# A three-layer decoder block: the coupling net's first layer and its twisted counterpart by three products in place of four

### Which function is being tuned?

```python
def _twist(x):
    o_r, o_i, p_r, p_i = jnp.split(x, 4, axis=-1)
    return jnp.concatenate([p_r, -p_i, -o_r, o_i], axis=-1)
def _coupling_net(h, w1, b1, w2, b2, w3, b3, w4, b4):
    h = _gelu(h @ w1 + b1)
    h = _gelu(h @ w2 + b2)
    h = _gelu(h @ w3 + b3)
    return jax.nn.sigmoid(h @ w4 + b4)
...
out = x
for _ in range(3):
    tf = _coupling_net(out, ...)
    combined = 0.7 * gf + 0.3 * tf        # gf: a net of x's mean over the tokens
    coupling = 0.1 + adaptive_range * (combined - 0.5) * 2.0
    out = out + coupling * _twist(out)
```

### What does the change do?

With W0 and W1 the two row halves of w1, the two products are X0 W0 + X1 W1 and X0 W1 - X1 W0 up to sign. They are now made from three: (X0 + X1) W0, X1 (W1 - W0) and X0 (W1 + W0); the first plus the second is h_a, the first minus the third is h_b. GpSimd makes the difference and the sum of the weights at setup, `cw1_hi` and `cw1_lo` hold three blocks each in place of two and a negated one, VectorE sums X0 and X1 for every sequence and ScalarE and VectorE split the sum; ScalarE copies the shared product into h_b, and VectorE adds and subtracts the others from psum, where ScalarE copied both. Every engine's list of calls is drawn up anew; of these only the start of TensorE's period and GpSimd's setup are shown.

```diff
-        cw1_hi, cw1_lo = sb("cw1_hi", [P, KT, D], F32R), sb("cw1_lo", [P, KT, D], F32R)
+        cw1_hi, cw1_lo = sb("cw1_hi", [P, 3, D], F32R), sb("cw1_lo", [P, 3, D], F32R)
...
-        cw1_mhi, cw1_mlo = sb("cw1_mhi", [P, D], F32R), sb("cw1_mlo", [P, D], F32R)
...
         x2T_hi, x2T_lo = sb("x2T_hi", [P, KT, L], F32R), sb("x2T_lo", [P, KT, L], F32R)
...
             def product3(dst, w_hi, w_lo, x_hi_, x_lo_, x_is_rhs=True):
-                n = 0
-                for k in range(KT):
+                n, last_n = 0, 3 * len(w_hi)
+                for k in range(len(w_hi)):
                     for w_, x_ in ((w_hi[k], x_hi_[k]), (w_lo[k], x_hi_[k]), (w_hi[k], x_lo_[k])):
                         a, b = (w_, x_) if x_is_rhs else (x_, w_)
                         n += 1
-                        t = mm(dst, a, b, start=n == 1, stop=n == 3 * KT)
+                        t = mm(dst, a, b, start=n == 1, stop=n == last_n)
                 return t
 
...
-                                     [x2T_lo[:, k, :] for k in range(KT)])
+                        t = product3(b[:, m * L:(m + 1) * L], [cw1_hi[:, 1, cs]], [cw1_lo[:, 1, cs]], [x2T_hi[:, 1, :]],
+                                     [x2T_lo[:, 1, :]])
                     t.then_inc(p_f, 1)
-                    freed[at] = [(a_f, done + 2), (a_ha, s + 1)]
+                    freed[at] = [(d_ha, s + 1)]
                 elif n == 1:
                     pe.wait_ge(a_f, done + 2)
                     for k in range(KT):
@@ -572,11 +572,24 @@
                 pe.wait_ge(d_x2, 2 * s + 2)
                 for m in range(KT):
                     cs = slice(m * P, (m + 1) * P)
-                    t = product3(banks[b][:, m * L:(m + 1) * L], [cw1_mhi[:, cs], cw1_hi[:, 0, cs]],
-                                 [cw1_mlo[:, cs], cw1_lo[:, 0, cs]], [x2T_hi[:, k, :] for k in range(KT)],
-                                 [x2T_lo[:, k, :] for k in range(KT)])
+                    t = product3(banks[b][:, m * L:(m + 1) * L], [cw1_hi[:, 2, cs]], [cw1_lo[:, 2, cs]], [x2T_hi[:, 0, :]],
+                                 [x2T_lo[:, 0, :]])
                 t.then_inc(p_tw, 1)
-                freed[b] = [(a_hb, s + 1)]
+                freed[b] = [(d_hb, s + 1)]
+
+            def shared_part(s):
+
+                if not live(s):
+                    return
+                b = bank_of["k1", s] = take(ring_m)
+                pe.wait_ge(set_pool, SET_POOL_ALL)
+                pe.wait_ge(d_sl, s + 1)
+                for m in range(KT):
+                    cs = slice(m * P, (m + 1) * P)
+                    t = product3(banks[b][:, m * L:(m + 1) * L], [cw1_hi[:, 0, cs]], [cw1_lo[:, 0, cs]], [x2s_hi[:, :]],
+                                 [x2s_lo[:, :]])
+                t.then_inc(p_k1, 1)
+                freed[b] = [(a_k1, s + 1)]
 
             pe.wait_ge(set_pool, SET_POOL)
             pe.wait_ge(set_dve, 1)
...
                     src = h_pre[:, :, :]
+                elif n == 0:
+                    sc.wait_ge(d_ha, s + 1)
...
 
-            def keep_a(s):
-                if not live(s):
-                    return
-                sc.wait_ge(p_f, FP * s + 2)
-                sc.wait_ge(d_f, FD * (s - 1) + 3)
-                sc.wait_ge(l_tw, 2 * s)
+            def keep_shared(s):
+                if not live(s):
+                    return
+                sc.wait_ge(p_k1, s + 1)
+                sc.wait_ge(d_f, FD * (s - 1) + 6)
                 sc.wait_ge(set_pool, SET_POOL_ALL)
-                act(h_a[:, :, :], banks[bank_of["f", s, 0, 0]].rearrange("p (m t) -> p m t", m=KT), ACT.Copy).then_inc(a_ha, 1)
-
-            def keep_b(s):
-                if not live(s):
-                    return
-                sc.wait_ge(p_tw, s + 1)
-                sc.wait_ge(d_f, FD * (s - 1) + 6)
-                act(h_b[:, :, :], banks[bank_of["tw", s]].rearrange("p (m t) -> p m t", m=KT), ACT.Copy).then_inc(a_hb, 1)
+                act(h_b[:, :, :], banks[bank_of["k1", s]].rearrange("p (m t) -> p m t", m=KT), ACT.Copy).then_inc(a_k1, 1)
+
+            def sum_high(s):
+                if not live(s):
+                    return
+                sc.wait_ge(d_xs, s + 1)
+                sc.wait_ge(p_k1, s)
+                act(x2s_hi[:, :], x2s, ACT.Copy).then_inc(a_sh, 1)
...
+            def x2_sum(s):
+                if not live(s):
+                    return
+                ve.wait_ge(a_f, FA * s + 1)
+                ve.wait_ge(p_k1, s)
+                tt(x2s, x2T[:, 0, :], x2T[:, 1, :], ALU.add).then_inc(d_xs, 1)
+
+            def sum_low(s):
+                if not live(s):
+                    return
+                ve.wait_ge(a_sh, s + 1)
+                tt(x2s_lo[:, :], x2s, x2s_hi[:, :].bitcast(F32), ALU.subtract).then_inc(d_sl, 1)
+
+            def plain_part(s):
+                if not live(s):
+                    return
+                ve.wait_ge(p_f, FP * s + 2)
+                ve.wait_ge(a_k1, s + 1)
+                ve.wait_ge(l_tw, 2 * s)
+                tt(h_a[:, :, :], banks[bank_of["f", s, 0, 0]].rearrange("p (m t) -> p m t", m=KT), h_b[:, :, :],
+                   ALU.add).then_inc(d_ha, 1)
+
+            def cross_part(s):
+                if not live(s):
+                    return
+                ve.wait_ge(p_tw, s + 1)
+                ve.wait_ge(d_ha, s + 1)
+                tt(h_b[:, :, :], h_b[:, :, :], banks[bank_of["tw", s]].rearrange("p (m t) -> p m t", m=KT),
+                   ALU.subtract).then_inc(d_hb, 1)
...
-                e.tensor_copy(cw1_hi[:, :, :], cw1_raw[:, :, :]).then_inc(set_cw, 1)
+                tt(h_b[:, 0, :], cw1_raw[:, 1, :], cw1_raw[:, 0, :], ALU.subtract)
+                tt(h_b[:, 1, :], cw1_raw[:, 1, :], cw1_raw[:, 0, :], ALU.add).then_inc(set_cw, 1)
+                e.tensor_copy(cw1_hi[:, 0, :], cw1_raw[:, 0, :])
                 po.wait_ge(set_cw, 1)
-                tt(cw1_lo[:, :, :], cw1_raw[:, :, :], cw1_hi[:, :, :].bitcast(F32), ALU.subtract).then_inc(set_cw, 1)
-                ts(cw1_mhi[:, :], cw1_hi[:, 1, :].bitcast(F32), -1.0, None, ALU.mult)
+                e.tensor_copy(cw1_hi[:, 1:3, :], h_b[:, :, :]).then_inc(set_cw, 1)
                 po.wait_ge(set_cw, 2)
-                ts(cw1_mlo[:, :], cw1_lo[:, 1, :].bitcast(F32), -1.0, None, ALU.mult).then_inc(set_pool, 1)
+                tt(cw1_lo[:, 0, :], cw1_raw[:, 0, :], cw1_hi[:, 0, :].bitcast(F32), ALU.subtract)
+                tt(cw1_lo[:, 1:3, :], h_b[:, :, :], cw1_hi[:, 1:3, :].bitcast(F32), ALU.subtract).then_inc(set_pool, 1)
...
             po.wait_ge(set_pool, 2)
 
             po.wait_ge(set_dve, 1)
+            weights(0)
             masked(0, 0)
             masked(0, 1)
             masked(0, 2)
+            masked(0, 3)
             times_g(0, 0)
-            masked(0, 3)
             times_g(0, 1)
             times_g(0, 2)
             times_g(0, 3)
...
-    nc = bacc.Bacc("TRN2", target_bir_lowering=False, num_devices=1)
+    nc = bacc.Bacc("TRN2", target_bir_lowering=False, num_devices=1, dynamic_dma_scratch_size=1024)
```

TensorE's period, in part:

```diff
@@ -604,60 +617,61 @@
             k_tile(0, 0)
             q_pair(0, 0)
             k_tile(0, 1)
-            k_tile(0, 2)
+            scores(0, 0, 0)
             xcT(1, 0)
             xcT(1, 1)
-            scores(0, 0, 0)
+            k_tile(0, 2)
             in_z(1, 0)
             scores(0, 0, 1)
             for p in range(2, NSEQ - 1):
                 f, a, m = p - 2, p - 1, p
                 values(f - 1, 1)
+                turn(f, 0)
                 layer(f - 2, 2, 3)
+                in_z(a, 1)
+                cb(a)
+                w_o(f - 1, 0)
                 v_tile(f, 0)
-                cb(a)
-                in_z(a, 1)
-                turn(f, 0)
-                w_o(f - 1, 0)
+                w_o(f - 1, 1)
+                q_pair(f, 1)
+                turn(f, 1)
                 scores(f, 1, 0)
                 scores(f, 1, 1)
-                turn(f, 1)
-                w_o(f - 1, 1)
-                q_pair(f, 1)
-                turn(f, 2)
                 y_pair(a, 0)
                 y_pair(a, 1)
                 y_pair(a, 2)
+                scores(f, 2, 0)
                 y_pair(a, 3)
-                scores(f, 2, 0)
                 bcdt(m)
+                turn(f, 2)
                 k_tile(f, 3)
                 in_x(m, 0)
+                v_tile(f, 1)
                 turn(f, 3)
-                v_tile(f, 1)
                 x2_turn(f - 1)
                 scores(f, 2, 1)
                 scores(f, 3, 0)
                 turn(f, 4)
-                turn(f, 5)
                 mean_square(a)
                 out_proj(a)
+                turn(f, 5)
+                shared_part(f - 1)
+                turn(f, 6)
                 layer(f - 1, 0, 0)
+                ctxT(a)
+                turn(f, 7)
                 v_tile(f, 2)
-                ctxT(a)
                 layer(f - 1, 0, 1)
-                turn(f, 6)
                 glob(f - 1, 0)
-                turn(f, 7)
```

(188 more changed lines are left out.)

794 lines of the change are left out of this document (381 added, 413 removed).

### What does the profiler show before the change?

The page is one execution under the profiler, slowest core; times in us unless marked ns, Lnnn a source line. Parts: engine busy times, 40 slices in busy tenths (PEclk is TensorE's granted clock), DMA queues, the critical chain, the costliest instruction groups (busy, mean ns, idle before and its releaser), DMA issues.

```text
span 3687.5 us, 79359 instructions
## 1 busy us (share of the span) xinstructions
PE 3615.9 (98%) x26880; PEld 3100.3 (84%) x26880; DVE 3158.2 (86%) x7458; ACT 3081.8 (84%) x7558; POOL 1801.5 (49%) x3084
## 2 busy tenths in 40 slices
PE   5999999999999999999999999999999999999997
PEld 4888888888888888888888888888888888888885
DVE  6888888888988888888888889888888888888874
ACT  5788888888888888888888888888888888888874
POOL 3355454454554554554554545545545545545442
PEclk9999999999999999999999999999999999999997
DMA  3212212212112112112122121121121121221210
GB/s 100 59 45 59 61 40 67 60 41 67 52 50 67 51 50 64 52 52 64 37 67 61 40 67 56 45 67 51 50 64 54 50 64 45 59 61 40 67 31 24
DMA packets 312355, 203.27 MB, mean 55 GB/s; under 512 B 55056, under 2 KB 310928, under 8 KB 311952
## 3 DMA queue, kind: packets, MB, share of 16 engines
q1 hardware_dynamic: 311952, 198.20, 18.5%
HBM read 180.17 MB, written 17.96 MB: 54 GB/s over the span
## 4 chain that ended last, share of the span: by engine, by line
PE 96%; ACT 1%; DVE 1%; POOL 1%; issue 0%; POOLq 0%; DVEq 0%; ACTq 0%
PE psum L264 36%; PE psum L466 10%; PE psum L482 9%; PE psum L454 9%; PE psum L361 6%; PE psum L493 6%; PE psum L529 5%; PE psum L349 5%; PE psum L535 2%; PE psum L544 2%; PE psum L333 1%; PE psum L394 1%; PE psum L506 1%; PE psum L323 1%; PE psum L372 1%; PE psum L556 1%
## 5 line engine op out<-in xcount | busy, mean ns | idle before, releaser
L1030 ACT ACTIVATE prob<-psum,nmax 128x376 f32<-128x376 f32 x1024 | 587.2, 580 | 7.7 <-DVE nmax L1743 6.1
L2480 POOL TENSOR_TENSOR Lm<-Lm,G 128x384 f32<-128x384 f32 x512 | 497.8, 1013 | 87.0 <-DVE out_sb L1871 69.2
L466 PE MATMUL psum<-ident,prob 128*128 128x128 f32 (+1 forms) x3072 | 483.0, 276 | 3.5 <-DVE probT L1766 1.2
L1743 DVE TENSOR_REDUCE nmax<-psum 128x2 f32<-128x752 f32 x512 | 473.8, 926 | 7.0 <-PE psum L454 6.7
L466 PEld LDWEIGHTS psum<-ident,prob 128*128 128x128 f32 (+1 forms) x3072 | 355.2, 141 | 66.0 <-issue 46.3
L1508 DVE SCALAR_TENSOR_TENSOR u<-psum,par,u 128x255 f32<-128x255 f32 (+5 forms) x960 | 401.7, 467 | 1.7 <-ACT u L904 0.9
L1040 ACT ACTIVATE probT<-psum 128x384 f32<-128x384 f32 x512 | 253.4, 495 | 168.2 <-PE psum L466 160.8
L264 PE MATMUL psum<-x_hi,w_in_hi 128*128 128x256 f32 (+1 forms) x1152 | 344.7, 299 | 17.2 <-DVE w_in_lo L1899 7.9
L482 PE MATMUL psum<-probT,V 128*64 128x256 f32 (+1 forms) x3072 | 360.5, 383 | 1.0 <-ACT probT L1040 0.7
L264 PE MATMUL psum<-x_hi,w_in_lo 128*128 128x256 f32 (+1 forms) x1152 | 325.4, 282 | 0.0
L264 PE MATMUL psum<-x_lo,w_in_hi 128*128 128x256 f32 (+1 forms) x1152 | 324.6, 282 | 0.0
(11 more groups left out here) (225 smaller groups left out, 11857.1 us busy)
## 6 DMA issues: line engine op xcount, KB each, us to landing
Lm<-cum_row SPq DMA_DIRECT2D x64, 1024.0 KB, 5.1
Lm<-cum_row SPq DMA_DIRECT2D x64, 512.0 KB, 6.5
invT<-inv_row SPq DMA_DIRECT2D x256, 128.0 KB, 3.0
xT_sb<-in_xT SPq DMA_DIRECT2D x64, 256.0 KB, 2.7
x_sb<-in_x SPq DMA_DIRECT2D x64, 256.0 KB, 2.9
result<-out_sb SPq DMA_DIRECT2D x64, 256.0 KB, 2.3
inv_row<-inv_t SPq DMA_DIRECT2D x512, 1.0 KB
ctx_sb<-in_ctx SPq DMA_DIRECT2D x64, 120.0 KB, 2.1
```

The source lines that it names most:

```text
L466: t = tr(banks[b][0:m, j * P:(j + 1) * P], prob[:, r, j0:j0 + m], ident[:, :])
L1030: act(prob[:, r, :], b[:, 0:NK], ACT.Exp, bias=nmax[:, n:n + 1], accum_out=psum_row[:, n:n + 1]).then_inc(a_exp, 1)
L1743: e.tensor_reduce(nmax[:, 2 * n:2 * n + 2], psum[:, b:b + 2, 0:NK], AX.X, ALU.max, negate=True).then_inc(d_max, 1)
L2480: t = tt(Lm[:, h, :], Lm[:, h, :], G[:, :], ALU.mult)
```

### How long did it take before?

| | |
|---|---|
| time, median of 3 | 3687.12 us |
| the profiled execution's own time | 3689.46 us |
| its span, first to last instruction | 3687.5 us |
| PE (TensorE matmul) busy | 3615.9 us, 98%, 26880 matmuls |
| PEld (weight load) | 3100.3 us, 84% |
| DVE (VectorE) | 3158.2 us, 86%, 7458 instructions |
| ACT (ScalarE) | 3081.8 us, 84%, 7558 instructions |
| POOL (GpSimd) | 1801.5 us, 49% |
| mean granted clock of TensorE | 0.994 |
| chain that ended last | PE 96%; ACT 1%; DVE 1%; POOL 1% |

### What was predicted before the run?

The prediction took TensorE to bound the kernel, busy 999.94 us between 1000 and 2000 us. From 3687 us it took 38 for saved matmuls and added 4, about 3652, and predicted 3651 us, range 3636 to 3672.

### Faster or slower?

About level: a run takes 0.2% less time than it did.

| | before | after |
|---|---|---|
| time, median (20 runs each) | 3687.9 us | 3680.03 us |
| ratio after / before | | 0.998, 95% interval 0.9973 to 0.9986 |
| span of the profiled execution | 3687.5 us | 3678.1 us |
| TensorE matmuls | 26880 | 26496 |
| steady period, one sequence to the next | 56.03 us | 55.97 us |

The account below looks back on a forecast made before the run.

Parts of the forecast that it names:

- That no engine makes TensorE wait, so that the order of the calls and the hand-offs cost next to nothing: Steady state: time is the sum of TensorE's issue times if no other engine makes it wait; new orders a few us.
- The saving, 0.6 us a sequence: First layer and twisted counterpart on TensorE: 24 matmuls become 18, 3.04 us becomes 2.45 a sequence, 38 us over 64 sequences.
- VectorE's extra work doesn't fill it up: Four added VectorE operations: 2.0 us a sequence, 130 us in all, from 88% to about 91% of the steady time.
- The longer chain shows only in the last sequence, about 3 us, and the setup may cost a microsecond or two: x2T to first layer: four more short steps, about 3 us; weight split ahead of GpSimd's first masks, one or two us.
- The two shared psum banks and the longer chain as the way to the other side, over 0.7 us a sequence: VectorE's extra 2 us on two shared banks and the longer chain stall TensorE; about 3700 us; chance of slower 0.03.
- The sum: Whole kernel: 3687 - 38 + 4, given as about 3652 us, then predicted as 3651 us.

### Why was the prediction wrong?

**The main cause.** The arrangement that three products need cost TensorE almost as much as the matmuls that it saved. With 6 matmuls a sequence put back into the changed kernel, so that it had 24 as before, it took 3728.0 us, against 3688.8 us for the kernel before in the same rounds (3687.9 in those of the change itself): three groups in the ring of two psum banks, the hand-offs by ScalarE and VectorE and the new lists cost 39 us together. Without those 6 it took 3680.0 us, 47.9 us less. What was left is a gain of 7.9 us. The 39 us are mostly waits of TensorE: with 24 matmuls in both kernels the steps that are longer than usual, where a call waits, came to 0.94 us a sequence and not 0.36, and with 18 they were still 0.85. These waits hardly show as idle time, since matmuls overlap.

The lists of before did not keep such a gain either. With nothing changed but 6 of the 24 matmuls left out, the kernel before stayed at 3687.4 us (ratio 0.9995, 0.9985 to 1.0004): the steps around one later call grew by 0.68 us a sequence, as its psum bank is freed by ScalarE behind a table load of 1.28 us and an exp. There the other engines' hand-offs were as tight as TensorE's own work.

**That no engine makes TensorE wait, so that the order of the calls and the hand-offs cost next to nothing (missed; this is the step that failed).** The prediction took the time as the sum of TensorE's issue steps, from 999.94 us busy of 1000, put 4 us against the saving of 38, and allowed new orders "a few us either way". They cost 39 us. The busy share was true and didn't mean that nothing holds TensorE: a chain of ScalarE that ends just when TensorE's other work ends shows as no wait at all, and neither does a start that is up to 0.16 us late. The Trainium skill, "Perfetto Trace Analysis", section "Identifying the Most-Contended Engine", says that the matmul busy share is no good measure of how close a kernel is to the engine's peak. This case agrees: in the kernel before with 1.4% of the matmuls left out the share was 99.2% and the time the same.

**The saving, 0.6 us a sequence (right as a price).** The steps of the products fell from 3.09 to 2.46 us a sequence, and the 6 matmuls are worth 47.9 us, 0.76 us a sequence, in the changed kernel. In the lists of before the same number, at the same product, is worth nothing. What a matmul is worth depends on what the calls behind it wait for.

**VectorE's extra work doesn't fill it up (right).** It went to 91% of the steady time. With 0.66 us a sequence taken from it the time stayed, 3679.1 against 3680.0 us; more was not taken away.

**The longer chain shows only in the last sequence, about 3 us, and the setup may cost a microsecond or two (wrong).** Of the 9.4 us between the two profiled spans 3.5 us come from the 0.06 us shorter mean period; 2.1 us come from a shorter start (the first global net begins 155.4 and not 157.5 us after the first instruction) and 3.7 us from a shorter end (29.8 and not 33.5 us behind the last one's). The longer chain shows in every sequence instead, as 0.32 us before the second layer, where it was 0.14. VectorE's add is not what makes it: with the first activation made free of it (with tanh for gelu, 3675.3 against 3676.7 us) the wait stayed, and only with ScalarE's copy of the shared product out of the way too did it go. This copy now stands ahead of the table load, which ran under the 12 matmuls before and now starts when only the last of the 6 matmuls behind the copied product is still to start. The Trainium skill, "ScalarE: Activation LUTs", section "What ACT_TABLE_LOAD costs", gives 1283 ns for such a load, and the trace has 1.28 us. It adds about 1.4 us of drain for each switch; here the copy ended 0.02 us before the load and the gelu started 0.01 us after it, so the measurement decides and a switch cost 1.3 us.

**The two shared psum banks and the longer chain as the way to the other side, over 0.7 us a sequence (right as a mechanism, with too small a chance).** With the matmul count held the waits grew by 0.58 us a sequence. The prediction put it down to VectorE's load, but 0.66 us less of that changed nothing; the largest wait, 0.32 us, is the chain of ScalarE's copy, table load and gelus. The ring itself held TensorE in two variants: with the three products in the order of the kernel before, the second product waited 2 us a sequence for a bank and the kernel took 3912.2 us; with the copy that frees the shared product's bank left out of the changed kernel, it took 3745.3 us.

**The sum.** 3687 - 38 + 4 is 3653, which was written as 3652 and then as 3651 us; this changes nothing in the outcome.

**What stays open.** How the 39 us divide between the third bank, the hand-offs and the lists was not measured, nor which wait sets the new period. Taking away single waits didn't show it: three table loads fewer a sequence gave 3.3 us with overlapping spreads (3678.2 to 3683.6 and 3675.8 to 3680.8 us), and the add out of the way 1.5 us more, on another chip and with the period as it was (55.92 and 55.91 us). Moving the table load ahead of the copy was not tried, nor matmuls left out in another place, nor a third bank for the ring, nor the smaller DMA scratch size of the changed kernel by itself.

### What carries over to other kernels?

An engine that is 99.99% busy in the profile can still be held by others: before pricing what its lost work is worth, look at the call behind it in the timeline, and at what that call waits for, a bank or an input, with the time at which it came free. If that is within the time to be saved, the gain ends there. Two runs tell much before the whole change is written: the work simply left out of the old order (here it gained nothing), and the new order with the old amount of work (here it cost 39 us). Price the new arrangement by such a run and don't put it at nothing because the other engines' mean load is under 100%. Count psum banks as well as matmuls: one more product in a ring of two cost more than the matmuls that it saved until the lists were drawn anew.

### What did the runs show of the hardware?

- Step and length of a matmul differ: 256 columns of fp32r by 128x128 are shown 0.28 us long and start 0.117 us apart; a start up to 0.16 us late leaves the busy share whole.
- A matmul that reads the output of ScalarE started 0.14 us after the activation ended (2057.14 to 2057.28). The step of the held matmul itself was longer as well: 0.29 us for the second layer's first (256 columns of fp32) where 0.215 is its step when nothing held it, and 0.21 for L544's first (128 columns) where it is 0.11.
- Between matmuls that use 64 rows or 64 columns of the array and ones of full shape the steps were longer by 0.14 to 0.20 us in all (from transposes to scores 0.20, from scores to transposes 0.15), of the same size in both kernels and in every sequence. The kernel before has 15 such changes a sequence, about 2.6 us together.
- A switch of ScalarE's table cost 1.28 us and 0.03 us around it, with nothing more of idle time beside it.
